# Another order in front of the loop of a two-batch macaron block

## The edit

TensorE multiplies a tile of ones by itself, four times ahead of the products of W_k and W_c and twice behind them; the results go to a PSUM bank that is written again before it is read. The products of W_k and W_c go to pd instead of pc and pb. mu_r, mu_k and the ffn's W_k are loaded ahead of chunk 1 of x, on semaphores of their own. In every mix x_k is made before x_r and has its own semaphore, so that the k products wait for x_k alone. Chunk 1's transposes and its copy move from the front into the loop, behind chunk 0's k products and its relu and square. ScalarE's rounding of wq and wv moves behind the copy of chunk 2, and GpSimd's low halves behind the norms of chunks 2 and 3.

```diff
--- before.py
+++ after.py
@@ -170,6 +170,7 @@
         x_r = [place(f"x_r{i}", [P, KT, CH], fp32, qs_at[1] + i * TILE)[:] for i in range(2)]
         x_k = [rden[:, i * KT:(i + 1) * KT, :] for i in range(2)]
         diff = place("diff", [P, KT, CH], fp32, ks_at[1])[:]
+        warm = place("warm", [P, CH], fp32, ks_at[0])
         prod = place("prod", [P, BPC, C], fp32, ks_at[1] + TILE)[:]
         kact = [probs[i] for i in range(2)]
         gate = [probs[2 + i][:].rearrange("p a (b c) -> p (a b) c", b=BPC // KT) for i in range(2)]
@@ -200,6 +201,8 @@
         banks = [t[:, i, :] for t in (pa, pb, pc, pd) for i in range(2)]
 
 
+        mu_loaded, wk_ffn_loaded = sem("mu_loaded"), sem("wk_ffn_loaded")
+        k_mixed, warm_set = sem("k_mixed"), sem("warm_set")
         w_loaded, wc_zeroed, wc_loaded, wk_loaded = sem("w_loaded"), sem("wc_zeroed"), sem("wc_loaded"), sem("wk_loaded")
         raw_w_loaded, bias_loaded, wo_loaded = sem("raw_w_loaded"), sem("bias_loaded"), sem("wo_loaded")
         b_val_loaded = sem("b_val_loaded")
@@ -305,8 +308,11 @@
             sp.wait_ge(wc_zeroed, 1)
             for i in range(2):
                 sp.dma_start(wc_pair[i * LAT:(i + 1) * LAT, i * HD:(i + 1) * HD], wc_t).then_inc(wc_loaded, 16)
+            for dst, src in ((mur, mu_r), (muk, mu_k)):
+                sp.dma_start(dst[:], src).then_inc(mu_loaded, 16)
+            sp.dma_start(w_k[:], ffn_wk).then_inc(wk_ffn_loaded, 16)
             load_x0(1)
-            for dst, src in ((mur, mu_r), (muk, mu_k), (w_k, ffn_wk), (w_r, ffn_wr), (w_v, ffn_wv)):
+            for dst, src in ((w_r, ffn_wr), (w_v, ffn_wv)):
                 sp.dma_start(dst[:], src).then_inc(w_loaded, 16)
             for dst, src in ((wq_raw, wq), (wv_raw, wv)):
                 sp.dma_start(dst, src).then_inc(raw_w_loaded, 16)
@@ -478,7 +484,7 @@
                     if w == 1 and c == NCH - 1:
                         with pe.If(b < BATCH - 1):
                             transposes(b + 1, 0, 0)
-                    pe.wait_ge(mixed, ff(b, w, c) + 1 + 1)
+                    pe.wait_ge(k_mixed, ff(b, w, c) + 1)
                     pe.wait_ge(k_relu, ff(b, w, c) + 1)
                     if w == 1 and c == 0:
                         pe.wait_ge(o_added, b * NBLK + (2 * BPC + 2))
@@ -488,6 +494,13 @@
                                       start=kt == 0, stop=kt == KT - 1)
                     last.then_inc(k_made, 1)
 
+                    if w == 0 and c == 0:
+                        with pe.If(b < 1):
+                            transposes(0, 0, 1)
+                            pe.wait_ge(w_loaded, 16 * 2)
+                            pe.wait_ge(consts_set, 3)
+                            pe.wait_ge(kc_copied, 3)
+                    pe.wait_ge(mixed, ff(b, w, c) + 1 + 1)
                     pe.wait_ge(gate_ready, ff(b, w, c) + 1)
                     if w == 1 and c == 0:
                         pe.wait_ge(o_added, b * NBLK + NBLK)
@@ -605,28 +618,31 @@
                               start=True, stop=True)
                 last.then_inc(den_made, 1)
 
-            pe.wait_ge(ident_set, 1)
             pe.sem_inc(valued, NP_BUF)
             pe.sem_inc(den_made, GROUPS)
-
+            def keep_warm(n):
+                for i in range(n):
+                    mm(pb[:, i % 2, :], warm[:, 0:P], warm[:], start=True, stop=True)
+
+            pe.wait_ge(warm_set, 1)
+            keep_warm(4)
             pe.wait_ge(wk_loaded, 32)
             pe.wait_ge(wc_loaded, 32)
             for p in range(PAIRS):
                 if p == PAIRS // 2:
+                    pe.wait_ge(ident_set, 1)
                     transposes(0, 0, 0)
                 for ct in range(KT):
-                    mm(pc[:, ct, p * 2 * HD:(p + 1) * 2 * HD], wk_raw[:, p, ct * P:(ct + 1) * P], wc_pair[:],
+                    mm(pd[:, ct, p * 2 * HD:(p + 1) * 2 * HD], wk_raw[:, p, ct * P:(ct + 1) * P], wc_pair[:],
                        start=True, stop=True)
             per = P // (2 * HD)
             for p in range(PAIRS):
                 r = p % per
-                last = mm(pb[32 * r:32 * (r + 1), 0, p // per:p // per + 1], wc_pair[:], b_k_raw[:, p:p + 1],
+                last = mm(pd[32 * r:32 * (r + 1), 0, C + p // per:C + p // per + 1], wc_pair[:], b_k_raw[:, p:p + 1],
                           start=True, stop=True)
             last.then_inc(kc_done, 1)
-            pe.wait_ge(w_loaded, 16 * 5)
-            pe.wait_ge(consts_set, 3)
-            transposes(0, 0, 1)
-            pe.wait_ge(kc_copied, 3)
+            keep_warm(2)
+            pe.wait_ge(wk_ffn_loaded, 16)
 
             with pe.Fori(0, BATCH) as b:
                 ffn(b, 0)
@@ -766,6 +782,9 @@
                     A(kact[c % 2][:], pb[:], ACT.Relu).then_inc(k_relu, 1)
                     act.wait_ge(k_relu, ff(b, w, c) + 1 + 1)
                     A(kact[c % 2][:], kact[c % 2][:], ACT.Square).then_inc(kact_ready, 1)
+                    if w == 0 and c == 0:
+                        with act.If(b < 1):
+                            copy_xnt(0, 0, 1)
                     if w == 0 and c == 2:
                         with act.If(b < 1):
                             act.wait_ge(wo_raw_loaded, 16)
@@ -776,6 +795,11 @@
                     A(gate[c % 2].rearrange("p (a b) c -> p a (b c)", a=2), pc[:], ACT.Sigmoid).then_inc(gate_ready, 1)
                     if c + 2 < NCH:
                         copy_xnt(b, 2 * w, c + 2)
+                        if w == 0 and c == 0:
+                            with act.If(b < 1):
+                                act.wait_ge(raw_w_loaded, 32)
+                                A(w_q[:], wq_raw, ACT.Copy).then_inc(w_high, 1)
+                                A(w_val[:], wv_raw, ACT.Copy).then_inc(w_high, 1)
                     elif w == 0:
                         copy_xnt(b, 1, c + 2 - NCH)
                     elif c == NCH - 1:
@@ -800,13 +824,8 @@
             act.sem_inc(den_copied, 2)
             copy_xnt(0, 0, 0)
             act.wait_ge(kc_done, 1)
-            A(w_kc[:], pc[:, :, 0:C], ACT.Copy).then_inc(kc_copied, 1)
-            A(b_kc[:], pb[:, 0, 0:KT], ACT.Copy).then_inc(kc_copied, 1)
-            act.wait_ge(kc_copied, 2)
-            copy_xnt(0, 0, 1)
-            act.wait_ge(raw_w_loaded, 32)
-            A(w_q[:], wq_raw, ACT.Copy).then_inc(w_high, 1)
-            A(w_val[:], wv_raw, ACT.Copy).then_inc(w_high, 1)
+            A(w_kc[:], pd[:, :, 0:C], ACT.Copy).then_inc(kc_copied, 1)
+            A(b_kc[:], pd[:, 0, C:C + KT], ACT.Copy).then_inc(kc_copied, 1)
 
             with act.Fori(0, BATCH) as b:
                 ffn(b, 0)
@@ -921,13 +940,15 @@
 
             for c in range(2):
                 ln_power(0, 0, c)
-            pool.wait_ge(w_high, 2)
-            for low, whole, high in ((w_q_low, wq_raw, w_q), (w_val_low, wv_raw, w_val)):
-                g.tensor_tensor(low[:], whole, high[:].bitcast(fp32), ALU.subtract).then_inc(w_low, 1)
             with pool.Fori(0, BATCH) as b:
-                for st in range(2):
-                    for c in range(2 if st == 0 else 0, NCH):
-                        ln_power(b, st, c)
+                for c in range(2, NCH):
+                    ln_power(b, 0, c)
+                with pool.If(b < 1):
+                    pool.wait_ge(w_high, 2)
+                    for low, whole, high in ((w_q_low, wq_raw, w_q), (w_val_low, wv_raw, w_val)):
+                        g.tensor_tensor(low[:], whole, high[:].bitcast(fp32), ALU.subtract).then_inc(w_low, 1)
+                for c in range(NCH):
+                    ln_power(b, 1, c)
                 with pool.If(b < 1):
                     pool.wait_ge(wo_high_made, 1)
                     g.tensor_tensor(wo_parts[1][:], wo_raw, wo_parts[0][:].bitcast(fp32),
@@ -1020,11 +1041,11 @@
                 if c >= 2 or ahead:
                     dve.wait_ge(gate_made, ff(b, w, c - 1))
                 link(now, v.tensor_tensor(diff, cur[:, :, 1:CH + 1], cur[:, :, 0:CH], ALU.subtract))
-                for dst, mu in ((x_r, mur), (x_k, muk)):
+                for dst, mu, made in ((x_k, muk, k_mixed), (x_r, mur, mixed)):
                     for kt in range(KT):
                         last = v.scalar_tensor_tensor(dst[c % 2][:, kt, :], diff[:, kt, :], mu[:, kt:kt + 1],
                                                       cur[:, kt, 0:CH], ALU.mult, ALU.add)
-                last.then_inc(mixed, 1)
+                    last.then_inc(made, 1)
 
             def add_ffn(b, w, c):
                 dve.wait_ge(ffn_made, ff(b, w, c) + 1)
@@ -1079,13 +1100,14 @@
             dve.sem_inc(summed, NP_BUF)
             for s in (ffn_read, mixed, g_read):
                 dve.sem_inc(s, 1)
+            v.memset(warm[:], 1.0).then_inc(warm_set, 1)
             normalise(0, 0, 0)
-            normalise(0, 0, 1)
-            dve.wait_ge(w_loaded, 16 * 5)
-            dve.wait_ge(consts_set, 3)
+            ln_stats(0, 0, 1)
+            dve.wait_ge(mu_loaded, 16 * 2)
```

(3 more changed lines are left out.)

## The computation

```python
x = x + 0.5 * ffn(layernorm(x))
x = x + attention(layernorm(x))      # 16 heads, latent 64, causal
x = x + 0.5 * ffn(layernorm(x))

def ffn(x):                          # x_prev: the token before
    xr = mu_r * x + (1 - mu_r) * x_prev
    xk = mu_k * x + (1 - mu_k) * x_prev
    return sigmoid(xr @ W_r) * (square(relu(xk @ W_k)) @ W_v)
def attention(x):
    q, k, v = x @ Wq + bq, x @ Wk + bk, x @ Wv + bv
    qc = q @ Wc                      # per head, 16 to 64
    return softmax(causal(qc @ k.T / 8)) @ v @ Wo + bo
```

## Where the time went without the edit

| | |
|---|---|
| median of 3 executions | 1202.21 us (1200.91 to 1205.28) |
| profiled execution, its time and its span | 1199.62 us, 1197.8 us |
| TensorE matmuls (PE) busy | 1159.5 us, 97% |
| VectorE (DVE) busy | 991.2 us, 83% |
| ScalarE (ACT) busy | 745.1 us, 62% |
| GpSimd (POOL) busy | 299.7 us, 25% |
| chain that ended last | PE 82%, DVE 7%, issue 4%, DMA 2%, POOL 2%, ACT 1% |

### Its profile

How to read it: one execution, slowest core, us unless ns; L and a number is a source line. 1 busy time by engine, 2 the same in 40 slices (tenths; PEclk the granted TensorE clock), 3 DMA queues, 4 the chain that set the end, 5 groups by cost and what they waited for, 6 DMA issues and landing times.

```text
span 1197.8 us, 21938 instructions
## 1 busy us (share of the span) xinstructions
PE 1159.5 (97%) x6356; PEld 622.0 (52%) x6356; DVE 991.2 (83%) x1265; ACT 745.1 (62%) x924; POOL 299.7 (25%) x363
## 2 busy tenths in 40 slices
PE   6999899999999999999999999999999999999997
PEld 5777633333333333389767775333333333336885
DVE  4885578999999999977878765989999999998774
ACT  3344277887787787852343433787887787787232
POOL 3033322133233233201011422223233233231110
PEclk9999989999999999999999998999999999999999
DMA  6034754264264261121220358165264254220211
GB/s 250 37 129 188 142 111 53 74 111 66 72 104 73 72 113 48 36 73 36 72 72 1 141 171 148 42 92 87 73 101 74 74 101 76 73 72 11 62 53 53
DMA packets 43588, 102.96 MB, mean 86 GB/s; under 512 B 10304, under 2 KB 18624, under 8 KB 36800
## 3 DMA queue, kind: packets, MB, share of 16 engines
q1 hardware_dynamic: 43520, 102.14, 37.0%
HBM read 59.92 MB, written 25.43 MB: 71 GB/s over the span
## 4 chain that ended last, share of the span: by engine, by line
PE 82%; DVE 7%; issue 4%; DMA 2%; POOL 2%; ACT 1%; DVEq 0%; SPq 0%; POOLq 0%; ACTq 0%
PE pc L596 39%; PE pd L522 7%; PE pa L583 7%; PE pb L583 4%; PE pd L510 3%; PE pd L583 3%; PE pc L496 3%; PE pb L487 3%; PE pc L712 2%; PE pb L541 2%; PE pc L541 2%; PE pa L470 1%; PE pa L604 1%; PE pb L712 1%; DVE acc L1205 1%
## 5 line engine op out<-in xcount | busy, mean ns | idle before, releaser
L1205 DVE TENSOR_TENSOR acc<-acc,probs 128x1024 f32<-128x1024 f32 (+3 forms) x528 | 560.2, 1061 | 40.4 <-POOL probs L960 25.3
L596 PE MATMUL pc<-probs,vb 128*64 128x512 f32 (+3 forms) x2560 | 523.1, 541 | 1.7 <-POOL probs L960 1.6
L960 POOL TENSOR_SCALAR_AFFINE_SELECT probs<-probs 128x256 f32<-128x256 f32 x256 | 213.8, 842 | 525.9 <-ACT probs L872 523.7
L596 PEld LDWEIGHTS pc<-probs,vb 128*64 128x64 f32 x2560 | 160.9, 137 | 269.4 <-issue 220.5
L872 ACT ACTIVATE probs<-pa 128x1024 f32<-128x1024 f32 (+3 forms) x208 | 186.0, 894 | 143.4 <-PE pa L583 133.1
L872 ACT ACTIVATE probs<-pb 128x1024 f32<-128x1024 f32 (+2 forms) x224 | 208.4, 930 | 11.3 <-DVE acc L1205 8.7
L872 ACT ACTIVATE probs<-pd 128x1024 f32<-128x1024 f32 (+3 forms) x208 | 181.5, 872 | 8.5 <-DVE acc L1198 3.8
L583 PEld LDWEIGHTS pa<-qs,ks 49*128 49x128 f32 x416 | 39.0, 184 | 145.1 <-ACT probs L872 105.9
L583 PE MATMUL pa<-qs,ks 49*128 49x512 f32 (+3 forms) x416 | 96.8, 462 | 4.0 <-DVE slots L1075 2.3
L583 PE MATMUL pb<-qs,ks 49*128 49x512 f32 (+2 forms) x448 | 87.3, 383 | 2.4 <-issue 2.1
L583 PE MATMUL pd<-qs,ks 49*128 49x512 f32 (+3 forms) x416 | 77.0, 364 | 1.8 <-ACT probs L872 1.8
(11 more groups left out here) (139 smaller groups left out, 1510.5 us busy)
## 6 DMA issues: line engine op xcount, KB each, us to landing
vb<-slots SPq DMA_DIRECT2D x16, 1024.0 KB, 9.3
rden<-rden_scratch SPq DMA_DIRECT2D x32, 512.0 KB, 6.5
qs<-qk_scratch SPq DMA_DIRECT2D x96, 128.0 KB
ks<-qk_scratch SPq DMA_DIRECT2D x96, 128.0 KB
qk_scratch<-q_parts SPq DMA_DIRECT2D x8, 1024.0 KB, 4.2
qk_scratch<-k_parts SPq DMA_DIRECT2D x8, 1024.0 KB, 4.2
x_sb<-in_x SPq DMA_DIRECT2D x8, 512.0 KB, 3.5
out<-x_sb SPq DMA_DIRECT2D x8, 512.0 KB, 3.0
```

Of the source, the lines that this page charges most:

```text
L596: last = mm(pc[h * LAT:(h + 1) * LAT, c % 2, off:], vb[par][:, j, h * LAT:(h + 1) * LAT], probs[u % NP_BUF][:, h, off:], start=u in FIRST, ...
L960: g.affine_select(out=tile, in_=tile, compare_op=ALU.is_ge, fill=0.0, base=0, pattern=[[0, 2], [1, P]], channel_multiplier=-1).then_inc(ma ...
L1205: v.tensor_tensor(a, a, probs[u % NP_BUF][:, :, off:], ALU.add).then_inc(summed, 1)
```

## On the chip

About level: a run takes 0.3% less time than it did.

The changed kernel takes 1198.55 us (median of 19 executions, 1195.1 to 1201.55) beside 1202.2 us for the kernel before in the same rounds (1199.65 to 1206.01). The ratio is 0.997, with a 95% interval of 0.9959 to 0.998: 2.4 to 4.9 us of 1202.2 are gained, where 6 were forecast. The profiled execution took 1200.60 us with a span of 1198.8 us.

A forecast was written before the change was run, and what follows sets the result against it. Where the change acts, the prediction took VectorE, not TensorE, to bound the kernel. It took a gain of 6 us, between 4 and 8 us, with the other terms adding nothing: 1196 us, range 1192 to 1200.5.

The forecast's parts named there:

- the two likely cases: Whole kernel: faster by over 0.5% (chance 0.50), or within 0.5% (chance 0.46).
- VectorE's wait for GpSimd's subtractions would go: In front of chunk 2's normalisation: VectorE's whole idle time of 8.42 us goes when the subtraction moves behind chunk 3's norms.
- The faster rate of TensorE would hold for a part of the front: Front, up to chunk 1's mix: constant products speed TensorE up for a part only, a gain of 6 us.
- the upper case: Front: TensorE fast by the first products, chunk 0's products end near 18, chunk 1's mix near 22.8, gain 8 us.
- the lower case: Front: constant products speed up nothing, chunk 0's products end near 23.3, chunk 1's mix near 26.6, gain 4 us.
- The moved subtractions would add nothing: Behind chunk 3's norms: the moved subtraction, 4.6 us long, runs beside VectorE work of usual length and adds nothing.
- A delay in front would not be made up later: Chunks from chunk 1's mix on: TensorE is full, 11.30 us of 11.30, so a delay in front stays.
- x_k first would add nothing: In the mixes: x_k first gives VectorE slack, but TensorE is full in the chunks behind, so nothing is added.
- The feared way to a slower kernel: Full loop: late weight copies hold ScalarE, then GpSimd; the next norm waits for 5.8 us of subtractions; about 1209 us.

## Review

### Why the prediction's range held and one of its steps did not

The change gained 3.65 us by the medians (1198.55 for 1202.2; 2.4 to 4.9 by the interval), where 6 us were forecast with a range of 1192 to 1200.5 that holds the time. The main cause of the outcome is that GpSimd's moved subtractions held VectorE: the front of the kernel came 7.25 us earlier, and 5.15 us of that were lost at once, because a normalisation on VectorE took 6.53 us instead of 1.38 beside them. The forecast priced this at nothing. It was luck in part that the time still lies in the range: the range is 8.5 us wide, and the front gained more than the 6 us that were taken for it. The gain is 0.3%, so of the two likely cases the one with the smaller chance came (0.46, a change of at most 0.5%).

- VectorE's wait for GpSimd's subtractions would go: right. Before, VectorE stood idle for 8.42 us in front of chunk 2's normalisation; now it waits 1.70 us there, for rstd itself. With the move of the weights' rounding and subtractions alone, on the kernel before, chunk 1's mix came at 24.06 instead of 30.79; the whole change put it at 23.54.
- The faster rate of TensorE would hold for a part of the front, between 4 us (no part) and 8 us (all of it): the size was off by a little. With the constant products the rate was high from the first product on (the first sixteen products of W_k and W_c took 1.94 us for 3.60); chunk 0's transposes took 1.07 us for 1.95, its k products 3.70 us for 5.83 (0.63 of the time, where the upper case took half), and they ended at 19.25 where the upper case had 18. The mix of chunk 1 started 7.25 us earlier, where 6 us were taken. Without the constant products it started at 26.07 (the lower case had 26.6), and the kernel took 1203.34 us, as long as the kernel before (1203.57 us in the same runs).
- The moved subtractions would add nothing: wrong. They run on GpSimd from 31.19 to 36.99, and chunk 3's normalisation on VectorE, begun at 31.25, takes 6.53 us instead of 1.38. That is 5.15 us of the 7.25, and the lead at the next mix is 2.10 us. With the subtractions left out and the low halves set to zero the normalisation took 1.38 us, and the kernel 1194.7 us, ratio 0.9933 instead of 0.997.
- The reason given for that step was a row that did not carry it. Another subtraction of GpSimd's, of 4.61 us from 77.98 on, had run beside VectorE at its usual speed in the trace before (pairs of instructions in 1.28 and in 1.41 us; none of the two kinds takes over 0.69 and 0.75 us anywhere in the trace). But VectorE's instructions beside it read one tensor from PSUM and one from SBUF (pd and b_val, then pb and k_parts):

```profile
...
77.67 1.28 DVE L1075 TENSOR_TENSOR slots<-pd,b_val 128x512 f32<-128x512 f32 x2
...
80.46 1.41 DVE L1107 SCALAR_TENSOR_TENSOR k_parts<-pb,b_kc,k_parts 128x512 fp32r<-128x512 f32 x2 [1.51 <-ACT k_parts L824]
...
```

- What was held in these runs were a normalisation in SBUF (6.53 us for 1.38), a sum of two SBUF tensors (5.53 for 1.23) and a copy in SBUF (4.49 for 0.16); a product that read PSUM and SBUF kept its 1.22 us beside a subtraction.
- A delay in front would not be made up later: right within the first ffn. The lead of 2.10 us at chunk 2's mix was 2.10 us at the last product with the gate, and without the subtractions 6.86 us there were 6.87.
- x_k first would add nothing: nothing contradicts it. In the first ffn of the second batch chunk 1's mix and chunk 2's product with the gate lie 32.77 us apart before (617.10 to 649.87) and 32.78 us after (616.48 to 649.26). It was not run alone.
- The feared way to a slower kernel, in which the late weight copies hold up ScalarE and the norm of the next stage waits for GpSimd, did not come: the first ScalarE instruction behind the copies waited for TensorE's products and started at 31.70, and GpSimd stood idle for 9.35 us, waiting for VectorE, before its next rstd at 46.33.

The lead of 2.10 us and the gain of 3.65 us do not agree, and in the trace only 0.55 us of that lead were left when the first product with w_kc began (75.64 for 76.19), behind a stretch of TensorE at a granted clock of 0.54. Where the rest of the gain comes from is open.

The move of the subtractions was thus no escape in either place. Before, they cost VectorE most of an 8.42 us wait in front of a norm, of which 1.70 us remain without them; in the loop they cost it 5.15 us by holding its instructions. With that move alone, in the kernel before, chunk 1's mix came 6.73 us earlier and 1.94 us were left at the end of the first ffn (1201.11 us, ratio 0.9985). With the subtractions held until chunk 3 was normalised, the normalisation was free, the next copy in SBUF took 4.49 us instead of 0.16, and the kernel took 1201.06 us, ratio 0.9978.

What the three held kinds have in common in these traces is that they read and write SBUF alone: 4.49 us for a copy of two columns that came behind the start of a long subtraction, 6.53 us for the four instructions of a norm, 5.53 us for a sum of two SBUF tensors, beside 1.22 us (the usual time) for a product with one input in PSUM. That the place of the operands decides it is the author's estimate from these rows: no run moved an operand and left the rest as it was.

### What to carry to other kernels

GpSimd had time for its subtractions (it is busy for 25% of the span), and still they were not free: in the changed kernel they cost VectorE 5.15 us. Before a long GpSimd instruction is moved, look in the trace at what VectorE will run in those microseconds, and at where its operands lie. In these traces the three kinds of instruction that work in SBUF alone took 6.53 us for 1.38, 5.53 for 1.23 and 4.49 for 0.16 beside a subtraction, and those that read PSUM kept their time (1.22 us, and 1.28 and 1.41 us for two). The row of the two engines side by side at usual speed, at 77.98, was of the second kind, and the normalisation that it was to speak for was of the first. By those rows the place for GpSimd's subtraction here would be beside VectorE work that reads PSUM, as in the projections, if the low halves could be had later; that was not tried.

### What was not expected of the hardware

- The time by which the normalisation was longer is shown as busy. In the changed kernel VectorE is busy for 5.75 of the 5.80 us from 31.20 to 37.00 with two instructions begun, and the chain and the waits name no releaser for it. What gave it away on the page was the mean of the group at the same shape: the normalisations' mean went from 409 to 462 ns.
- A small instruction was not spared: with the subtractions held back, a copy of 128x2 numbers took 4.49 us instead of 0.16.
- It went both ways. In that kernel VectorE's addition came in first (34.23, the second subtraction at 34.45) and the second subtraction took 5.50 us instead of 4.57. In the changed kernel's front GpSimd's rstd, 0.23 us elsewhere, took 1.18 us from 12.96 on, beside VectorE's difference of two SBUF tensors, which ran from 12.82 to 14.05.
- TensorE was slow behind two of its idle stretches. In the changed kernel, behind 2.72 us of waiting for VectorE's long normalisation, the granted clock was 0.74 over the 6.50 us from 37.00 to 43.50, with eight transposes at 1.97 us instead of 1.07. Behind a wait of 1.90 us at the end of the first ffn it was 0.54 from 71.10 to 74.70, and a product of 128x512 took 0.63 us instead of 0.40. The length of the wait did not decide it alone: in the kernel before, behind a wait of 2.07 us, the clock was 1.00 from 30.90 to 37.40 and eight transposes took 1.09 us.
- In the front of the kernel before, the granted clock is given as 1.00 (from 7.90 to 19.00) while the same transposes take 1.95 us, for 1.04 at 42.20, so there the durations show the slow rate and that column does not.
